# Cross attentions of a decoder: operations placed anew in every engine's order, and four of the eight transfers of the high query parts issued by GpSimd

## The chip, the cores and the metric

The kernel runs on one core of one Trainium2 chip. The metric is the device time of one execution in microseconds, from runs of the whole program. TensorE multiplies matrices and transposes, VectorE and ScalarE compute elementwise (and alone read TensorE's results out of PSUM), GpSimd computes on SBUF and issues transfers, SyncE only issues transfers. In the profile the engines are PE (its weight loads PEld), DVE, ACT, POOL and SP.

## The reference

Two decoder layers over x of 64 sequences, 128 tokens, 128 features, in float32. Each layer is a self attention (linear in layer 0, with rotary positions in layer 1), a cross attention to a context of 64 x 120 x 128, and a mixture of experts. All have a layer norm ahead and a residual sum behind. The change touches the two cross attentions:

```python
qh = (q @ Wq.T + bq).reshape(B, Sq, HEADS, HEAD_SIZE)     # 16 heads of 8
kh = (k @ Wk.T + bk).reshape(B, Sk, HEADS, HEAD_SIZE)
vh = (v @ Wv.T + bv).reshape(B, Sk, HEADS, HEAD_SIZE)
scores = jnp.einsum('bqhe,bkhe->bhqk', qh, kh) / jnp.sqrt(jnp.float32(E))
probs = jax.nn.softmax(scores, axis=-1)
attn = jnp.einsum('bhqk,bkhd->bqhd', probs, vh)
out = attn.reshape(B, Sq, E) @ Wo.T + bo
```

The second one adds the logarithm of an abundance per key to the scores. The kernel does this by multiplying the values, and the column of ones that gives the sum, by the abundance.

## The kernel before

x lies in SBUF for the whole program (x_sb). Six phases follow one another with a barrier between: linear attention (a, until about 524 us), cross attention (c, 525 to about 1003), experts, scrambled self attention (a, from about 1750), weighted cross attention (c, 2450 to about 2920), mixture of experts. One function, attention_phase, writes all four attentions; kind "cross" and "weighted" set its flag cross.

**A step** is two sequences (G = 2), so a phase has 32 steps. Queries and keys are split into a high part (rounded, by ScalarE in high_parts, L419) and a low part (the rest, by VectorE in low_parts, L565), so that one-pass matmuls give nearly float32 scores. The parts are laid out by transfers inside SBUF: q_hi and k_blocks for the plain scores, and q_blocks (high, high again, low, and a row of maxima) and k_stack (high, low, high, ones) for the transposed scores, each of them in two buffers by the step's parity.

The steps of the pipeline, with the names used below. *n* runs over 8 groups of four heads of one sequence:

- stats, rstd, norm: layer norm of the inputs (VectorE, ScalarE L378 and L381, VectorE); xnT: their transpose (TensorE L732); lnT: its copy (ScalarE L451)
- qk: query and key projection (TensorE L739, L743), high, low: their parts; v: value projection (TensorE L754), its copy with the bias (VectorE L581)
- scores n (TensorE L775) and max n (VectorE L607): each query's negative maximum
- maxT: transpose of the maxima (TensorE L725), its copy c_negmaxT (ScalarE L425), which a transfer puts into q_blocks (L265)
- scoresT n: transposed scores with the maximum subtracted (TensorE L788); exp n (ScalarE L457); values n: four value matmuls (TensorE L800), whose last column of each head is the sum
- for each sequence 0 and 1: take: copy of the attended rows out of PSUM, c_outT (ScalarE L390); outT: transpose (TensorE L705); division by the sum (VectorE L506, L509); attT: transpose (TensorE L710) and copy (VectorE L515); y: output projection (TensorE L714), added to x (VectorE L520)

out_ps is a single PSUM bank, so values 4 wait until take 0 is done, and values 0 of the next step until take 1 is. post, where outT, attT and y go, is a single bank too.

**What sets the order.** Each engine runs its own instructions in the order in which step(t) writes them, and waits on semaphores. step(t) runs over ten slots. Slot n holds one scores group of step t - 1 and, from slot 2, one scoresT group of step t - 2; further operations are tied to slots by hand. In a cross attention TensorE's order in one pass is, with the step's lag behind a slash:

```
before: scores0/1 xnT/0 values5/3 scores1/1 values6/3 attT0/3 scores2/1 scoresT0/2 values7/3 y0/3
        scores3/1 scoresT1/2 qk/0 scores4/1 scoresT2/2 values0/2 outT1/3 scores5/1 scoresT3/2 values1/2
        v/0 scores6/1 scoresT4/2 values2/2 attT1/3 scores7/1 scoresT5/2 values3/2 y1/3 scoresT6/2 maxT/1
        scoresT7/2 outT0/2 values4/2
```

run_steps (L203) writes out the first 5 steps and the last ones, and puts the rest into a loop of two steps a pass.

**Transfers.** SyncE issues per step, in this order: the maxima of t - 2 (place_maxima, 1), the high query parts of t - 1 twice over (place_q, L276, 8), the context of t + 1 (load_ctx, L248, 1), and q_hi and k_blocks of t (place_for_maxima, L292 and L295, 1 + 4). GpSimd's step (L317) adds the output bias to x (L323), waits until the transposed scores of t - 2 are done, issues k_stack (L335, 3) and the low query parts (L350, 4), waits for the values of t - 2 and copies the values of t into v_ext (L363 to L367). high_parts waits until all transfers of the same buffer two steps ago have landed (stack_high, stack_low, max_in).

## Time and profile before

| | |
|---|---|
| median of 3 runs | 3571.76 us (3571.15 to 3585.74) |
| the profiled execution | 3575.9 us, of which the profile's span is 3574.2 |
| busy over the span | PE 82%, PEld 47%, DVE 61%, ACT 48%, POOL 27% |
| granted TensorE clock | 0.886 of 2.4 GHz |
| transfers | 236.9 MB, 25.5% of the DMA engines' time from SyncE's queue, 10.8% from GpSimd's |
| DVE c_negmax L607 | x512, 650 ns each |
| ACT c_probs L457 | x512, 596 ns each |

Busy time of the whole span averages over six phases with different limits, so the two cross attentions have to be read by themselves. A matmul's row shows its start and a modelled duration; consecutive ones overlap, and what counts for the step is the distance between starts and the idle time in square brackets, with what ended it behind the arrow.

### The profile page before, as it was taken

What the parts mean: (1) busy time and instruction counts of PE and PEld (TensorE: products, weight loads), DVE (VectorE), ACT (ScalarE), POOL (GpSimd) and SP (SyncE); (2) the same over time, 40 slices, a digit from 0 to 9 for tenths busy, and PEclk for the clock granted to TensorE, in tenths of its full rate; (3) what the DMA queues carried; (4) which work ended last, traced back from release to release, by engine and by line L of the source; (5) the groups of instructions that cost most, each with busy time, mean ns of one, the idle gap of its engine ahead of it and who ended that gap; (6) DMA issues with size and microseconds to landing.
All of it is one profiled execution on the core that took longest, in us unless ns stands there. A gap on an engine that the chain in (4) does not pass through costs nothing. (4 is left out here: it accounts for less than half of the span.)

```text
span 3574.2 us, 72183 instructions
## 1 busy us (share of the span) xinstructions
PE 2929.1 (82%) x21120; PEld 1693.2 (47%) x21120; DVE 2177.0 (61%) x5591; ACT 1712.9 (48%) x3446; POOL 973.9 (27%) x1634
## 2 busy tenths in 40 slices
PE   4777767888849999999668887876888859999997
PEld 2444434454422222222134444443555538888887
DVE  5666665666646666666445555554666646666664
ACT  2222224455538888888534444443555533333332
POOL 4333323333300000000165656552434410000000
PEclk9888888999969999999877878776999969999999
DMA  4333323333336656666254445442434420000001
GB/s 90 50 53 53 53 43 82 85 83 84 80 72 124 120 117 118 117 117 118 54 63 59 63 61 62 59 62 51 88 86 87 88 60 1 1 0 0 0 0 48
DMA packets 240153, 236.93 MB, mean 66 GB/s; under 512 B 154190, under 2 KB 208976, under 8 KB 235700
## 3 DMA queue, kind: packets, MB, share of 16 engines
q1 hardware_dynamic: 197555, 169.75, 25.5%
q0 software_dynamic: 42496, 65.92, 10.8%
q8 instruction: 52, 0.85, 0.1%
q14 instruction: 50, 0.40, 0.0%
HBM read 84.65 MB, written 8.39 MB: 26 GB/s over the span
## 5 line engine op out<-in xcount | busy, mean ns | idle before, releaser
L1030 ACT ACTIVATE f_act_out<-f_hid 128x512 f32<-128x512 f32 x1024 | 529.0, 612 | 129.1 <-PE f_hid L1208 128.1
L607 DVE TENSOR_REDUCE c_negmax<-c_bank 128x4 f32<-128x480 f32 x512 | 332.7, 650 | 268.6 <-PE c_bank L775 268.2
L457 ACT ACTIVATE c_probs<-c_bank 120x512 f32<-120x512 f32 x512 | 305.3, 596 | 338.0 <-PE c_bank L788 336.4
L1414 ACT ACTIVATE f_silu<-f_bank 128x512 f32<-128x512 f32 x256 | 151.6, 598 | 351.8 <-PE f_bank L1541 351.6
L607 DVE TENSOR_REDUCE a_negmax<-a_bank 128x4 f32<-128x512 f32 x256 | 175.5, 686 | 228.8 <-PE a_bank L775 224.9
L1084 DVE SCALAR_TENSOR_TENSOR f_prod<-f_exp,f_b,f_spread 128x512 f32<-128x512 f32 x256 | 188.9, 750 | 201.5 <-PE f_exp L1216 184.7
L800 PE MATMUL a_bank<-a_probs,a_v_ext 128*32 128x128 f32 x4096 | 257.0, 340 | 64.7 <-ACT a_outT L390 56.2
L1216 PE MATMUL f_exp<-f_act_out,f_w 128*32 128x512 f32 x2048 | 291.5, 643 | 1.2 <-DVE f_prod L1084 1.1
L788 PE MATMUL a_bank<-stacks_q_blocks,stacks_k_stack 96*128 96x512 f32 (+1 forms) x512 | 270.6, 531 | 20.6 <-issue 9.8
L1208 PE MATMUL f_hid<-f_h_stack,f_w 50*128 50x512 f32 x1024 | 240.6, 503 | 55.3 <-ACT f_act_out L1030 54.8
L775 PE MATMUL c_bank<-stacks_k_blocks,stacks_q_hi 128*128 128x480 f32 x512 | 254.1, 498 | 21.3 <-DMA stacks_k_blocks<-c_k_parts 19.9
L457 ACT ACTIVATE a_probs<-a_bank 128x512 f32<-128x512 f32 x256 | 154.1, 602 | 241.0 <-PE a_bank L788 239.7
L800 PE MATMUL c_bank<-c_probs,c_v_ext 120*32 120x128 f32 x4096 | 222.3, 292 | 46.2 <-ACT c_outT L390 39.6
L1208 PEld LDWEIGHTS f_hid<-f_h_stack,f_w 50*128 50x128 f32 x1024 | 94.2, 193 | 341.4 <-ACT f_act_out L1030 310.0
L1511 DVE TENSOR_TENSOR f_h<-f_bank,f_silu 128x512 f32<-128x512 f32 x256 | 174.1, 689 | 130.5 <-ACT f_silu L1414 72.2
L1548 PEld LDWEIGHTS f_bank<-f_wd,f_h 128*128 128x128 f32 x2048 | 248.0, 191 | 9.9
L1548 PE MATMUL f_bank<-f_wd,f_h 128*128 128x128 f32 x2048 | 248.8, 275 | 0.0
L788 PE MATMUL c_bank<-stacks_q_blocks,stacks_k_stack 97*120 97x512 f32 x512 | 223.9, 440 | 19.3 <-DMA stacks_q_blocks<-c_negmaxT 18.4
L335 POOL DMA_DIRECT2D stacks_k_stack<-c_k_parts x192 | 108.9, 571 | 479.8 <-PE c_bank L788 450.9
L775 PE MATMUL a_bank<-stacks_k_blocks,stacks_q_hi 128*128 128x512 f32 x256 | 173.6, 679 | 68.3 <-DMA stacks_k_blocks<-a_k_parts 61.3
L339 POOL DMA_DIRECT2D a_k_placed<-a_k_parts x256 | 157.5, 622 | 259.2 <-DVE a_k_parts L565 259.2
L1539 PE MATMUL f_bank<-f_x_hi,f_w_hi 128*128 128x512 f32 x512 | 212.5, 415 | 0.0
(229 smaller groups left out, 5747.5 us busy)
## 6 DMA issues: line engine op xcount, KB each, us to landing
f_spread<-f_scratch SPq DMA_DIRECT2D x256, 256.0 KB, 8.4
stacks_k_stack<-c_k_parts POOLq DMA_DIRECT2D x192, 120.0 KB, 3.2
stacks_q_blocks<-a_q_parts SPq DMA_DIRECT2D x512, 32.0 KB
stacks_q_blocks<-c_q_parts SPq DMA_DIRECT2D x512, 32.0 KB
stacks_k_stack<-a_k_parts POOLq DMA_DIRECT2D x96, 128.0 KB, 4.2
f_h_stack<-f_h_parts SPq DMA_DIRECT2D x96, 128.0 KB, 13.8
stacks_q_blocks<-a_q_parts POOLq DMA_DIRECT2D x256, 32.0 KB, 4.5
stacks_q_hi<-c_q_parts SPq DMA_DIRECT2D x64, 128.0 KB
```

Source lines behind the costliest of these rows:

```text
L457: act.activation(probs[:keys, n, :], scoreT_ps[n % 2][:keys, :], ACT.Exp, scale=scale).then_inc(probs_ready, 1)
L607: dve.tensor_reduce(out=negmax[:, B.ring, :].rearrange("p (j q) -> p j q", j=4)[:, :, g * G + b], in_=score_ps[n % 2][:, 0:4 * keys].rearr ...
L775: pe.matmul(score_ps[n % 2][:, 0:4 * keys], head(q_hi[B.ring][:], g, b, SEQ), heads4(k_blocks[B.ring][:], g, b, keys), start=True, stop=Tr ...
L788: pe.matmul(scoreT_ps[n % 2][:keys, :], head(k_stack[C.ring][0:rows], g, b, keys), heads4(q_blocks[C.ring][0:rows], g, b, SEQ), start=True ...
L800: pe.matmul(out_ps[32 * j:32 * j + 32, g * SEQ:(g + 1) * SEQ], v_ext[:keys, s.ring, b, 4 * g + j, :], probs[:keys, n, j * SEQ:(j + 1) * SE ...
L1030: act.activation(act_out[:, k % 16, :], hid_ps[:, k % HID_BANKS, :], ACT.Gelu).then_inc(act_ready, 1)
L1084: dve.scalar_tensor_tensor(out=prod[:, u % 4, g, :], in0=exp_ps[:, g, :], scalar=b2[:, half:half + 1], in1=spread[s.ring][:, 4 * jj + 2 * ...
L1208: pe.matmul(hid_ps[:, (2 * n + g) % HID_BANKS, :], w1[at:at + ROWS, 128 * c:128 * c + 128], h_stack[s.ring][at:at + ROWS, row, :], start=T ...
L1216: pe.matmul(exp_ps[32 * i:32 * i + 32, g, :], w2[:, 4 * half + i, :], act_out[:, (8 * u + 2 * i + g) % 16, :], start=True, stop=True, tile ...
L1511: dve.tensor_tensor(h[:, n % 4, :], u_ps[n % 2][:], silu[:, n % 2, :], ALU.mult).then_inc(h_ready, 1)
L1539: pe.matmul(ps[:], w_hi[:, col:col + 128], x_h, start=True, stop=False)
L1548: last = pe.matmul(y_ps[e % 2][:, b * EMB:(b + 1) * EMB], h[:, 2 * (e % 2) + c, b * SEQ:(b + 1) * SEQ], wd[:, e, c, :], start=(c == 0), st ...
```

## The change

In the cross attentions each operation gets a place in a step of 200 slots (AT): place 465 means step t - 2, slot 65. The helper due(t, slot, at) gives the step whose operation is due. TensorE's order becomes:

```
after:  y1/4 scoresT7/3 scores0/1 values4/3 xnT/0 scores1/1 outT0/3 values5/3 qk/0 attT0/3 scores2/1
        values6/3 y0/3 scoresT0/2 scores3/1 values7/3 scoresT1/2 scores4/1 v/0 scoresT2/2 scores5/1
        values0/2 outT1/3 scoresT3/2 scores6/1 values1/2 scoresT4/2 scores7/1 values2/2 attT1/3
        scoresT5/2 values3/2 scoresT6/2 maxT/1
```

ScalarE's and VectorE's, before and after (y stands for the addition to x, out for the division):

```
ACT before: lnT/0 exp0/2 exp1/2 high/0 take1/3 exp2/2 exp3/2 exp4/2 rstd/-1 exp5/2 exp6/2 take0/2 maxT/1 exp7/2
ACT after:  exp7/3 high/0 rstd/-1 exp0/2 take1/3 exp1/2 exp2/2 exp3/2 exp4/2 exp5/2 maxT/1 take0/2 exp6/2 lnT/-1
DVE before: max0/1 out0/3 max1/1 attT0/3 max2/1 max3/1 y0/3 low/0 max4/1 max5/1 out1/3 stats/-1 max6/1
            attT1/3 v/0 max7/1 norm/-1 y1/3
DVE after:  max0/1 out0/3 max1/1 attT0/3 max2/1 low/0 max3/1 y0/3 max4/1 max5/1 out1/3 max6/1 max7/1
            attT1/3 norm/-1 stats/-2 y1/3 v/0
```

SyncE issues four high query transfers in place of eight, and the context's load comes last in its step. GpSimd's step becomes: k_stack of t - 1 (3), the other four high query transfers of t, the bias, v_ext, the low query parts of t (4). The linear and the scrambled attention are written through the same helper. The loop has one pass less, the steps in front begin at -3, the tail begins at step 29 in place of 31, and ends at 36 in place of 34. The bank table turns_of_bank replaces the positions by parity.

```diff
     if cross:
-        uses = [("unused", 0)] + uses
-    if scrambled:
-        uses += [("vback", 1)]
-    if not linear:
-        uses += [("maxT", 1)]
-    pos = {name: n for n, (name, _) in enumerate(uses)}
-    n_max, n_sp, n_pool, n_shift = (4, 8, 4, 4) if scrambled else (5, 8, 7, 1)
+        turns_of_bank = [[("q", 0), ("v", 0)], [("xnT", 0), ("k", 0), ("maxT", 1)]]
+    elif scrambled:
+        turns_of_bank = [[("xnT", 0), ("k", 0), ("vback", 1)], [("q", 0), ("v", 0), ("maxT", 1)]]
+    else:
+        turns_of_bank = [[("xnT", 0), ("k", 0)], [("q", 0), ("v", 0)]]
+    bank_of = {name: n for n, turns in enumerate(turns_of_bank) for name, _ in turns}
+    n_max, n_sp, n_pool, n_shift = (4, 8, 4, 4) if scrambled else (5, 8, 7, 1) if linear else (5, 4, 11, 1)

     ctx = ExitStack()
...

-        SLOTS = 10
-
-        AT = {"act_high": 3, "act_rstd": 6, "dve_low": 3, "dve_stats": 5, "dve_v": 6, "dve_norm": 7}
+        SLOTS = 200
+
+        if cross:
+            AT = {"pe_scores": 207, "pe_scoresT": 465, "pe_xnT": 22, "pe_outT0": 629, "pe_values": [510, 530, 550, 570, 610, 630, 650, 670],
+                "pe_attT0": 646, "pe_y0": 651, "pe_qk": 43, "pe_outT1": 712, "pe_v": 100, "pe_attT1": 764, "pe_y1": 801, "pe_maxT": 388,
+                "act_exp": 460, "act_high": 23, "act_take1": 661, "act_rstd": -176, "act_take0": 565, "act_maxT": 362, "act_lnT": -14,
+                "dve_max": 200, "dve_out0": 609, "dve_attT0": 627, "dve_y0": 664, "dve_low": 48, "dve_out1": 706, "dve_attT1": 742,
+                "dve_stats": -219, "dve_v": 185, "dve_norm": -30, "dve_y1": 783}
...
+                "dve_group_v": 332, "dve_norm": -47, "dve_group_k": 354, "dve_vback": 395, "dve_y1": 776}
         if linear:
-            AT.update({"act_high": 4, "dve_low": 5})
-
-        def values_slot(n):
-
-            return n + 4 if n < 4 else n + 5
+            AT.update({"act_high": 83, "dve_low": 109})

         def live(s):
             return not s.static or 0 <= s.off < steps_n

+        def due(t, slot, at):
+
+            s = t.back(at // SLOTS)
+            return s if at % SLOTS == slot and live(s) else None
+
+        def starts(t):
...

             lead = 5
-            loops = (steps_n - lead) // 2
-            for t in range(lead):
+            loops = (steps_n - lead - 2) // 2
+            for t in range(-3, lead):
                 body(Step(0, t))
             with eng.Fori(0, loops) as i:
                 for u in range(2):
                     body(Step(i, lead + u))
-            for t in range(lead + 2 * loops, steps_n + 3):
+            for t in range(lead + 2 * loops, steps_n + 5):
                 body(Step(0, t))
...
-                if cross:
-                    load_ctx(Step(0, 0))
-
...
-                    for rep in range(2):
+                    for rep in range(n_sp // 4):
                         for j in range(4):
...
-                    if not linear and live(t.back(2)):
-                        place_maxima(t.back(2))
-                    if live(t.back(1)):
-                        place_q(t.back(1))
-                    if cross and live(t.back(-1)):
-                        load_ctx(t.back(-1))
-                    if not linear and live(t):
-                        place_for_maxima(t)
+                    if cross:
+                        if live(t.back(2)):
+                            place_maxima(t.back(2))
+                        if live(t.back(1)):
+                            place_q(t.back(1))
+                        if live(t):
+                            place_for_maxima(t)
+                        if live(t.back(-1)):
+                            load_ctx(t.back(-1))
...
+
+                def place_high_queries(s):
+                    r = s.ring
+                    need(pool, scoresT_mm, s.back(1).count(8, 0))
+                    pool.wait_ge(qhi_ready, s.count(1, 1))
+                    pass_waits(pool)
+                    for j in range(4):
+                        pool.dma_start(raw_words(q_blocks[r][32 + 8 * j:40 + 8 * j, j, :]), rows_of(q_parts, r, 0, j)).then_inc(stack_low[r], 16)
+
...
+                def step(t):
+                    if cross:
+                        if live(t.back(1)):
+                            place_keys(t.back(1))
+                        if live(t):
+                            place_high_queries(t)
+                        if live(t):
+                            add_bias(t)
+                        if live(t):
+                            extend_values(t)
+                        if live(t):
+                            place_low_queries(t)
+                    elif live(t):
...
                     for slot in range(SLOTS):
-                        n = slot - 2
-                        if not linear and live(C) and n >= 0:
-                            act.wait_ge(scoresT_mm, C.count(8, n + 1))
-                            need(act, values_mm, C.count(32, 4 * n - 28))
-                            act.activation(probs[:keys, n, :], scoreT_ps[n % 2][:keys, :], ACT.Exp, scale=scale).then_inc(probs_ready, 1)
-                        if slot == 3 and linear and live(t):
-                            features(t)
-                        if slot == AT["act_high"] and live(t):
-                            high_parts(t)
-                        if slot == 3 and live(t.back(3)):
-                            take_out(t.back(3), 1)
-                        if slot == AT["act_rstd"] and live(t.back(-1)):
-                            rstd_of(t.back(-1))
-                        if slot == 8 and live(C):
-                            take_out(C, 0)
-                        if slot == 8 and not linear and live(t.back(1)):
...
                     for slot in range(SLOTS):
-                        if not linear and live(B) and slot < 8:
-                            scores(B, slot)
-                        if live(C) and slot >= 2:
-                            scores_transposed(C, slot - 2)
-                        if slot == 0 and live(t):
-                            transpose_inputs(t)
-                        if slot == 9 and live(C):
-                            transpose_out(C, 0)
                         for n in range(8):
-                            if slot == values_slot(n) and live(C):
-                                values(C, n)
-                            if slot == values_slot(n) - SLOTS and live(D):
```

## Rows read from the trace of the kernel before

**Rows 1.** By stretch: from:to, length, PE, PEld, DVE, ACT, POOL, PEclk, DMA share, GB/s

```profile
540.00:630.00 90.00, 71.08 (x541) 41.40 (x541) 52.59 (x140) 38.45 (x87) 31.35 (x62) 0.88 0.39 81
...
720.00:810.00 90.00, 78.09 (x691) 44.79 (x689) 57.49 (x165) 47.17 (x105) 33.66 (x66) 0.98 0.37 83
```

**Rows 2.** TensorE's waits at 575 to 965: waiter <- releaser: total us, times, longest

```profile
PE c_bank L705 <- ACT c_outT L390: 20.3, 28, 0.7
...
PE c_bank L800 <- ACT c_outT L390: 19.2, 26, 0.8
...
PE c_bank L788 <- DMA stacks_q_blocks<-c_negmaxT: 13.5, 14, 2.0
```

**Rows 3.** The same view at 2530 to 2880, second cross attention

```profile
PE c_bank L705 <- ACT c_outT L390: 20.1, 27, 0.8
...
PE c_bank L800 <- ACT c_outT L390: 19.6, 25, 0.8
```

**Rows 4.** Timeline, first and last key projections of both cross attentions: start, us, engine

```profile
534.34 1.01 PE L743 MATMUL c_bank<-c_ctxT,c_wk 128*128 128x240 f32 x2
...
963.60 0.57 PE L743 MATMUL c_bank<-c_ctxT,c_wk 128*128 128x240 f32 x2
...
2459.58 1.01 PE L743 MATMUL c_bank<-c_ctxT,c_wk 128*128 128x240 f32 x2
...
2869.47 0.57 PE L743 MATMUL c_bank<-c_ctxT,c_wk 128*128 128x240 f32 x2
```

**Rows 5.** Timeline of one step of the second cross attention: TensorE and ScalarE

```profile
2717.04 0.28 PE L725 MATMUL c_bank<-const_ident,c_negmax 128*32 128x128 f32 x1
...
2717.72 0.59 ACT L390 ACTIVATE c_outT<-c_bank 128x512 f32<-128x512 f32 x1
...
2718.20 0.25 ACT L425 ACTIVATE c_negmaxT<-c_bank 32x128 fp32r<-32x128 f32 x1
...
2718.36 0.65 PE L705 MATMUL c_bank<-const_ident,c_outT 128*128 128x128 f32 x4 [0.75 <-ACT c_outT L390]
...
2721.65 0.46 PE L788 MATMUL c_bank<-stacks_q_blocks,stacks_k_stack 97*120 97x512 f32 x1
...
2722.40 0.49 PE L714 MATMUL c_bank<-c_wo,c_attendedT 128*128 128x128 f32 x2
...
2723.17 0.60 PE L739 MATMUL c_bank<-c_lnT,c_wq 128*128 128x256 f32 x2
...
2723.83 0.55 PE L775 MATMUL c_bank<-stacks_k_blocks,stacks_q_hi 128*128 128x480 f32 x1
...
2725.39 0.43 PE L800 MATMUL c_bank<-c_probs,c_v_ext 120*32 120x128 f32 x8 [0.78 <-ACT c_outT L390]
```

**Rows 6.** The same view of a step of the first cross attention

```profile
709.24 0.25 ACT L425 ACTIVATE c_negmaxT<-c_bank 32x128 fp32r<-32x128 f32 x1
...
713.80 0.46 PE L788 MATMUL c_bank<-stacks_q_blocks,stacks_k_stack 97*120 97x512 f32 x1 [0.97 <-DMA stacks_q_blocks<-c_negmaxT]
```

**Rows 7.** Timeline of the second cross attention: the two issuing queues (SPq, POOL)

```profile
2713.65 2.86 SPq L295 DMA_DIRECT2D stacks_k_blocks<-c_k_parts  x4
...
2718.28 1.71 POOL L335 DMA_DIRECT2D stacks_k_stack<-c_k_parts  x3 [4.83 <-PE c_bank L788]
...
2719.29 5.76 SPq L276 DMA_DIRECT2D stacks_q_blocks<-c_q_parts  x8
...
2719.31 0.48 PE L775 MATMUL c_bank<-stacks_k_blocks,stacks_q_hi 128*128 128x480 f32 x1
...
2719.98 2.19 POOL L350 DMA_DIRECT2D stacks_q_blocks<-c_q_parts  x4
...
2722.83 0.75 POOL L363 TENSOR_TENSOR c_v_ext<-c_v_raw,const_abundance 120x128 f32<-120x128 f32 x2 [0.66 <-PE c_bank L800]
```

**Rows 8.** DMA issues: out<-in, engine, xcount, KB each, median us from issue to landing

```profile
stacks_k_stack<-c_k_parts POOLq DMA_DIRECT2D x192, 120.0 KB, 3.2
...
stacks_q_blocks<-a_q_parts POOLq DMA_DIRECT2D x256, 32.0 KB, 4.5
```

More of the change, by code:

```diff
@@ new lines, in step @@
+                        for n in range(8):
+                            s = due(t, slot, AT["dve_max"] + 20 * n)
+                            if s and not linear:
+                                maximum(s, n)
+                            if linear and (s := due(t, slot, AT["dve_mask"] + 20 * n)):
+                                mask(s, n)
+                        if s := due(t, slot, AT["dve_out0"]):
+                            normalise_out(s, 0)
+                        if s := due(t, slot, AT["dve_attT0"]):
+                            take_attended(s, 0)
@@ L664, in _ @@
+                        if scrambled and (s := due(t, slot, AT["dve_vback"])):
+                            take_values_back(s)
+                        if s := due(t, slot, AT["dve_y1"]):
+                            add_y(s, 1)
                 run_steps(dve, step)
@@ L742, in project_qk @@
                     take_bank("k", t)
-                    pe.matmul(misc[pos["k"] % 2][:, 0:kn], wk[:], (ctxT if cross else lnT)[:, r, :], start=True, stop=True).then_inc(k_mm, 1)
+                    pe.matmul(misc[bank_of["k"]][:, 0:kn], wk[:], (ctxT if cross else lnT)[:, r, :], start=True, stop=True).then_inc(k_mm, 1)
                 def project_v(t):
@@ new lines, in step @@
+                        for n in range(8):
+                            s = due(t, slot, AT["pe_scores"] + 20 * n)
+                            if s and not linear:
+                                scores(s, n)
+                            if s := due(t, slot, AT["pe_scoresT"] + 20 * n):
+                                scores_transposed(s, n)
+                            if s := due(t, slot, AT["pe_values"][n]):
+                                values(s, n)
+                        if s := due(t, slot, AT["pe_xnT"]):
+                            transpose_inputs(s)
@@ L838, in _ @@
+                        if s and not linear:
+                            transpose_maxima(s)
                 run_steps(pe, step)
```

351 lines of the change are left out of this document (193 added, 158 removed).

## The prediction

> **What bounds the kernel now.** I read four views in this order. First the busy times and granted clock by stretch [rows 1]: in the first cross attention TensorE is busy for 78 of 90 us with a granted clock of 0.98 of its 2.4 GHz, VectorE for 57 and ScalarE for 47. No other engine is near full, so TensorE's instruction order is what matters there. Then TensorE's own waits inside both cross attentions. In 390 us of the first [rows 2] it idles 20.3 us before the transpose of the attended rows (L705) and 19.2 us before value matmuls (L800), both for ScalarE's copy c_outT, and 13.5 us before the transposed scores (L788) for the transfer of the maxima. In 350 us of the second [rows 3] the first two are there again, 20.1 and 19.6 us, and the third is gone.
>
> Third, the step time. The key projection (L743) comes once a step. From its first to its last instance, 31 steps apart, pass 963.60 - 534.34 = 429.3 us in the first cross attention and 2869.47 - 2459.58 = 409.9 us in the second [rows 4], so 13.85 and 13.22 us a step. Fourth, one step in order of time [rows 5]: it shows where the waits come from. After the transpose of the maxima (L725 at 2717.04) ScalarE still has an exponential and the copy of out (L390 at 2717.72) ahead of it, copies the maxima at 2718.20, and TensorE has stood 0.75 us before L705, which wants that copy of out at once. 7 us later the second copy holds a value matmul for 0.78 us. The two together are 1.53 of the 13.22 us. So TensorE has 11.7 us of work to issue per step, over 35 groups (8 scores, 8 transposed scores, 8 value groups, 11 others), 0.33 us each; that is the floor, and everything above it is waiting. I place things in the new order by that mean.
>
> **The change, part by part.** In the linear and the scrambled attention I listed each engine's operations of a steady step from both texts: same operations, same order, same bank before same bank. Only the edges of their loops differ (one loop pass less, two more steps written out, empty steps ahead of the first). I take 0 for it; no operation that computes is added or removed. No row shows such an edge by itself; -2 and +2 us are bounds of my choice, half a microsecond for each of the four loops.
>
> In the cross attentions the operations are the same too; the order isn't. (1) *outT0 against its copy.* Before, TensorE goes last scoresT, outT0, values 4. Now it goes maxima transpose, y1, last scoresT, scores 0, values 4, input transpose, scores 1, outT0, while ScalarE copies the maxima first and then out. The copy takes 0.59 us, with the copy of the maxima (0.25) ahead of it [rows 5]. It ends some 1.1 to 1.2 us after the transpose. TensorE first wants it for values 4, behind three groups, so at about 1.0 us; the wait of 0.75 us shrinks to 0 to 0.3. (2) *take1 against values 0.* Before, the query and key parts (two ScalarE instructions) stood between exponential 1 and the copy. Now they are done before exponential 0, and the copy stands before exponential 1, one slot pair after values 7. Values 0 come five groups after values 7. The wait of 0.78 us goes; bounds 0 and 0.3. (3) *The maxima's transfer.* From L725 to the first transposed scores pass 2721.65 - 2717.04 = 4.61 us in the second cross attention, of which 0.75 is the wait at L705, so 3.86 of work. The new order puts both output projections (at most 0.49 each) and the query and key projections (2723.83 - 2723.17 = 0.66) between the two [rows 5]: 4.5 to 5.5 us, and 14 groups by the mean are 4.7. The transfer is ready earlier, since ScalarE's copy starts at once and not 1.16 us after the transpose. In a step of the first cross attention that waits, the copy started at 709.24 and the scores went on at 713.80 [rows 6]: 4.6 us from copy to scores, which after a copy at +0.4 is +5.0. So that wait goes to 0 to 0.5 us in the first, and stays 0 in the second.
>
> (4) *Eight transfers of the high parts become four on SP.* Eight take SP 5.76 us (0.72 each), four key blocks 2.88 [rows 7]. SP gives up 2.9 us of its queue. Nothing waits for that in a steady step today; it pays for bringing the projections forward: the projections are the ninth and tenth group after the maxima transpose, the parts follow at about 4.6 us, and the last key block is issued at about 8.1, wanted at one step plus 0.7. Today it is issued by 2713.65 + 2.88 = 2716.53, and the scores that want it begin at 2719.31 without a wait [rows 7]: 2.8 us are enough. The new order leaves 11.95 + 0.7 - 8.1 = 4.5. Without that cover the first scores of the step would wait. The context's load moves behind the key blocks, to about 8.5, and the key projection reads it at 11.95 + 3.3 = 15.3: 6.8 us for 120 KB, where the keys' 120 KB take 3.2 [rows 8]; no row shows a landing of its own, and I take 0. (5) *GpSimd's queue.* It now waits for the transposed scores, then issues four high transfers, adds the bias, waits for values 7 of that step, extends the values, issues four low ones (2.19 us) and three of the keys (1.71 us). It used to be seven issues with a step to spare (the bias still has two: its first reader is the addition of y three steps on). Who waits: the transposed scores of that step, and ScalarE's next high parts into the same buffer, two steps on. Values 7 now end about 5.8 + 0.9 = 6.7 us after the maxima transpose (5.8 is 2722.83 - 2717.04, where GpSimd takes them up [rows 5, 7]). Adding 1.0 (0.75 and the copy of the row of ones), 2.2 and 1.7 gives 11.6; the last transfer lands 3.2 us after the start of its issue [rows 8], at 14.2. ScalarE wants the buffer when the query projection is out, at about one step + 3.0 + 0.6 = 15.5. It holds with 1.3 us to spare. With 4.5 us, what GpSimd's transfers take in the linear attention [rows 8], it holds exactly. So 0 for it, and this is the tightest chain of the new order. (6) *VectorE*: 57.5 of 90 us [rows 1] are 8.9 us a step. In a step of 11.9 that is 75%, and its new places (low parts two slots earlier, statistics two steps ahead) leave no operation wanted right after it is made.
>
> Here a rule speaks against the change. The trace shows a GpSimd issue at 0.55 to 0.57 us whichever VectorE instruction runs beside it [rows 7]. The Trainium skill (SBUF — State Buffer, Who interferes with whom) says that descriptors written by GpSimd can be held up by a VectorE copy or tensor_scalar with both operands in SBUF. One such pair a step, the normalisation, is here. Estimated by its duration in this trace it could hold GpSimd's queue by under 0.6 us, less than the 1.3 to spare; by the rule as by the row the sum stays.
>
> Sum: 11.7 us of work and 0.0 to 0.5 us left of waits, taken as 11.95 us. First cross attention: 31 x 11.95 = 370.5, with 3 us more for its first steps (a choice between 0 and 6: the granted clock of that stretch is 0.88 [rows 1]), so 373.5 against 429.3: -56. Second: 370.5 against 409.9: -39. The pipeline is a quarter step deeper at its end, twice: +3. Together -92. The profiled execution took 3575.9 us (span 3574.2), 4 above the median of 3571.8; I take the difference from the median: 3480.
>
> **The rivals.** *A: a wait survives.* Each of the three is about 0.75 us. If one stays, a step is about 12.7 us: 397 and 394 against 429.3 and 409.9, so -32 and -16, +3: -45, or 3526. For it speaks that values 4 want the copy of out within tenths of a microsecond of its end, and that ScalarE now stands still for the input transpose between exponentials 6 and 7. Against it, that each of them has work of at least its own length put in between. *B: the waits only move.* TensorE's order isn't the limit but a loop through VectorE (maximum to next scores), and the step stays at 13: 3555 to 3575. Against it, VectorE idles over a third of its time. This is also the case in which the change does not do what it says. *C, slower: GpSimd's queue becomes the bound.* The place is (5): its last key transfer lands too late for ScalarE's high parts. The price is one for one: a step is 11.9 + (landing - 4.5). It decides at 5.9 us, where a step is as long as the second attention's now; at 7 us it would be 14.4: 446 and 446 against 429.3 and 409.9, +53, with +3 for the end: 3628. For it, eleven issues in place of seven, in a fixed order behind two waits. Against it, the 3.2 us measured, with the same bytes moved as before. *D: all waits vanish and the lowered clock too*: 11.72 a step is -66 and -47: 3462.
>
> **How the numbers follow.** The sum with leftovers of 0 to 0.5 us a step (3465 to 3500): 0.56. D: 0.05. A, 3500 to 3545: 0.23. B: 0.08. C: 0.08. The likeliest is 3480. The range 3455 to 3540 holds the first three, 0.82 or so. About 0.5% (18 us) is what a measurement of this kernel can tell from no change; faster by more means under 3554: 0.86. Within: 0.06 (most of B). Slower: 0.08, from C.
>
> **What would show it.** L743 coming every 11.8 to 12.2 us in both attentions. TensorE's waits for c_outT under 10 us in each stretch where they were 40. No wait for the maxima's transfer over 0.5 us. SP waiting longer for the maxima, by about what it gave up. GpSimd waiting 2 us a step for transposed scores and not 7 to 8. Wrong if ScalarE's high parts wait on a transfer (C), if TensorE waits on c_negmax (B), or if the linear and scrambled attentions change by more than 2 us each.

## The result, and the profile after

The changed kernel takes 3416.7 us (median of 4 runs, 3412.4 to 3420.8), against 3572.8 for the kernel before: a ratio of 0.9555, 95% interval 0.9529 to 0.9582. That is 156 us less where 92 were forecast, and below the low end of the range (3455). The profiled execution spans 3417.9 us against 3574.2.

From the first transfer of weights of each phase (SyncE's load of c_wq in an attention) to that of the next, the phases changed by +3.0 (linear attention), **-85.7** (first cross attention, 482.0 to 396.3), 0.0 (experts), -1.1 (scrambled attention), **-71.6** (second cross attention, 469.1 to 397.5), and -0.8 us (mixture and end). So the whole gain lies where the change is. The linear attention's 3 us are not the change's for certain: in the profiles of the experiments below this phase takes 496.0 to 499.4 us, against 497.3 before and 500.3 here.

The stretches of 90 us inside the two cross attentions (columns as in [rows 1]):

```profile
720.00:810.00 90.00, 86.36 (x822) 51.48 (x820) 72.10 (x196) 57.16 (x123) 56.52 (x108) 1.00 0.38 100
...
2520.00:2610.00 90.00, 87.13 (x812) 52.22 (x811) 71.81 (x194) 57.68 (x125) 59.81 (x118) 0.98 0.38 102
```

TensorE is busy for 86 to 87 of 90 us where it was busy for 78 [rows 1], and VectorE for 72 where it was 57. The granted clock is as it was. GpSimd works for 56 to 60 us, with its eleven issues counted.

TensorE's waits over 340 us of the first cross attention (waiter, releaser, total, times, longest), to be set beside [rows 2]:

```profile
PE c_bank L861 <- ACT c_outT L446: 6.9, 29, 0.3
...
PE c_bank L849 <- DMA stacks_k_stack<-c_k_parts: 2.0, 2, 1.6
...
PE c_bank L836 <- DMA stacks_k_blocks<-c_k_parts: 0.6, 1, 0.6
```

The wait of the transposes (L766, before L705) for the copy of out is gone, that of the value matmuls fell to 0.25 us a step, the wait for the maxima's transfer is gone. A new one is there twice, for the keys in k_stack.

The first and the last key projections (L804, before L743) of both cross attentions, beside [rows 4]:

```profile
536.89 1.01 PE L804 MATMUL c_bank<-c_ctxT,c_wk 128*128 128x240 f32 x2
...
888.09 0.57 PE L804 MATMUL c_bank<-c_ctxT,c_wk 128*128 128x240 f32 x2
...
2375.61 1.01 PE L804 MATMUL c_bank<-c_ctxT,c_wk 128*128 128x240 f32 x2
...
2727.87 0.57 PE L804 MATMUL c_bank<-c_ctxT,c_wk 128*128 128x240 f32 x2
```

31 steps take 351.2 and 352.3 us, where they took 429.3 and 409.9: -78 and -58. The other 22 us of the two phases' gain lie ahead of the first and behind the last key projection, mostly behind: from the last one to the next phase it was 43.7 and 50.5 us and is 36.4 and 36.6.

One step of the first cross attention around the transpose of the maxima, TensorE and ScalarE by time, beside [rows 5]:

```profile
711.60 0.27 PE L786 MATMUL c_bank<-const_ident,c_negmax 128*32 128x128 f32 x1
...
711.98 0.27 ACT L481 ACTIVATE c_negmaxT<-c_bank 32x128 fp32r<-32x128 f32 x1 [0.29 <-PE c_bank L786]
...
712.16 0.59 ACT L446 ACTIVATE c_outT<-c_bank 128x512 f32<-128x512 f32 x1
...
712.16 0.38 PE L836 MATMUL c_bank<-stacks_k_blocks,stacks_q_hi 128*128 128x480 f32 x1
...
712.80 0.43 PE L861 MATMUL c_bank<-c_probs,c_v_ext 120*32 120x128 f32 x8 [0.26 <-ACT c_outT L446]
...
722.93 0.27 PE L786 MATMUL c_bank<-const_ident,c_negmax 128*32 128x128 f32 x1
```

ScalarE copies the maxima 0.38 us after the transpose began (before: 1.16), and the copy of out runs from 712.16 to 712.75. TensorE puts y1, the last scoresT and scores 0 in between and needs the copy for values 4 at 712.80. The next transpose of the maxima is at 722.93: a step is 11.33 us. It is so in both cross attentions, for 21 of 31 distances in the first.

Behind the last key projection, the second cross attention before and after (30 us up to the end of the phase; the third last column is the granted clock):

```profile
2885.00:2915.00 30.00, 26.59 (x180) 13.94 (x178) 7.58 (x22) 11.21 (x21) 0.00 (x0) 0.53 0.00 1
```

```profile
2733.00:2763.00 30.00, 25.49 (x262) 13.45 (x260) 13.87 (x39) 15.09 (x29) 9.97 (x20) 0.99 0.16 45
```

Before, this stretch ran near the lower of the two clock levels (0.53 of 2.4 GHz), now near the upper (0.99). Over the whole end, from the last key projection to the next phase, the granted clock was 0.67 before (50.5 us) and is 0.97 (36.6 us).

### The profile page after: what moved, and what is told of

It reads as the page before. It is cut to its first block and busy times, and to the rows that moved or that the text cites. A ratio compares the mean times of both kernels' runs of the same rounds, so it can differ in the third digit from the quotient of the medians.

```text
span 3417.9 us, 71787 instructions
## 1 busy us (share of the span) xinstructions
PE 2878.8 (84%) x21120; PEld 1678.6 (49%) x21120; DVE 2199.5 (64%) x5591; ACT 1723.4 (50%) x3446; POOL 1115.2 (33%) x1890
## 3 DMA queue, kind: packets, MB, share of 16 engines
q0 software_dynamic: 50688, 74.36, 11.5%
## 5 line engine op out<-in xcount | busy, mean ns | idle before, releaser
L849 PE MATMUL c_bank<-stacks_q_blocks,stacks_k_stack 97*120 97x512 f32 x512 | 247.5, 484 | 4.9 <-DMA stacks_k_stack<-c_k_parts 4.9
L836 PE MATMUL c_bank<-stacks_k_blocks,stacks_q_hi 128*128 128x480 f32 x512 | 212.6, 416 | 12.3 <-DMA stacks_k_blocks<-c_k_parts 10.6
L861 PEld LDWEIGHTS a_bank<-a_probs,a_v_ext 128*32 128x32 f32 x4096 | 97.2, 124 | 239.1 <-issue 147.0
```

The source lines that it names most:

```text
L836: pe.matmul(score_ps[n % 2][:, 0:4 * keys], head(q_hi[B.ring][:], g, b, SEQ), heads4(k_blocks[B.ring][:], g, b, keys), start=True, stop=Tr ...
L849: pe.matmul(scoreT_ps[n % 2][:keys, :], head(k_stack[C.ring][0:rows], g, b, keys), heads4(q_blocks[C.ring][0:rows], g, b, SEQ), start=True ...
L861: pe.matmul(out_ps[32 * j:32 * j + 32, g * SEQ:(g + 1) * SEQ], v_ext[:keys, s.ring, b, 4 * g + j, :], probs[:keys, n, j * SEQ:(j + 1) * SE ...
```

## The experiments

All are compared with runs of the kernel before on the same chip. The step columns are distances of the key projection in the profiled execution; "steps" is the time of the 31 distances, first and second cross attention, "end" the time from the last key projection to the next phase, and "clock" the granted clock in that end.

| kernel | places | transfers | ratio to before (95%) | steps, us | end, us | clock |
|---|---|---|---|---|---|---|
| before | old | old | 1 | 429.3, 409.9 | 43.7, 50.5 | 0.82, 0.67 |
| e14_before_loop_edges | old | old | 0.9954 (0.9939 to 0.9969) | 415.3, 412.6 | 52.1, 50.9 | 0.62, 0.63 |
| e1_old_all | old | old | 0.9941 (0.9920 to 0.9962) | 415.6, 413.0 | 51.4, 50.1 | 0.62, 0.67 |
| e2_old_places | old | new | 0.9871 (0.9852 to 0.9890) | 405.2, 400.5 | 45.0, 41.8 | 0.75, 0.90 |
| e3_old_transfers | new | old | 0.9714 (0.9688 to 0.9741) | 377.4, 381.8 | 36.8, 37.3 | 0.95, 0.97 |
| after | new | new | 0.9555 (0.9529 to 0.9582) | 351.2, 352.3 | 36.4, 36.6 | 0.97, 0.97 |
| e4_keys_early | new | keys 5 us earlier | 0.9620 (0.9601 to 0.9640) | 362.0, 363.6 | 36.7, 37.0 | 0.96, 0.97 |
| e11_low_before_values | new | keys 2 us earlier | 0.9587 (0.9563 to 0.9610) | 357.0, 355.3 | 37.7, 37.9 | 0.92, 0.93 |
| e5_values4_behind | values 4 later | new | 0.9542 (0.9519 to 0.9565) | 347.3, 349.3 | 36.9, 37.3 | 0.94, 0.95 |
| e7_take0_first | take 0 earlier | new | 0.9539 (0.9515 to 0.9563) | 343.1, 343.0 | 37.1, 37.2 | 0.93, 0.94 |
| e15_take0_and_later_values | take 0 earlier | keys 1 us earlier | 0.9521 (0.9497 to 0.9546) | 340.7, 343.4 | 41.8, 38.0 | 0.79, 0.93 |

The end's length goes with its clock, also where the instructions are the same: the kernel before and e14 have the same 284 matmul rows there, in 43.7 us at 0.82 and in 52.1 us at 0.62; e7 and e15 have the same 307 rows, in 37.1 us at 0.93 and in 41.8 at 0.79.

### Undoing the parts: e1, e2, e3

e1_old_all writes the old places and the old transfers in the changed kernel's text:

```diff
-        if cross:
-            AT = {"pe_scores": 207, "pe_scoresT": 465, ...}
-        else:
-            AT = {"pe_scores": 200, "pe_scoresT": 441, ...}
+        AT = {"pe_scores": 200, "pe_scoresT": 441, ...}
...
-    n_max, n_sp, n_pool, n_shift = ... else (5, 4, 11, 1)
+    n_max, n_sp, n_pool, n_shift = ... else (5, 8, 7, 1)
...
+                        if live(t.back(-1)):
+                            load_ctx(t.back(-1))
                         if live(t):
                             place_for_maxima(t)
-                        if live(t.back(-1)):
-                            load_ctx(t.back(-1))
```

GpSimd's calls in a step, which stand one below the other in the text, are then:

```
after: place_keys(t-1), place_high_queries(t), add_bias(t), extend_values(t), place_low_queries(t)
e1:    add_bias(t), place_keys(t), place_low_queries(t), extend_values(t)
```

> The changed kernel's text with the old places of the three engines' operations and the old transfers (eight on SyncE, seven on GpSimd, each in the old order). Only what the change does outside the cross attentions' order is left: the loop's edges and the helper. If the edges cost nothing: 3570 to 3577 us, ratio to before within 0.2%. If they carry part of the gain or of a loss: outside that, and the linear attention longer by the 3 us seen in the changed kernel.

Measured: 3555.6 us (3550.5 to 3563.5), 0.9941. My expectation of nothing was wrong: 20 us come with the loops' edges and the helper. The linear attention (496.8 us) is not longer, so its 3 us in the changed kernel didn't come with them.

e2_old_places takes only the first part of the edit (old places, new transfers), e3_old_transfers only the others (new places, old transfers).

> Old places on TensorE, VectorE and ScalarE, new transfers (four high ones on GpSimd, new order of both queues). Theory (the order of the engines makes the gain, the transfers only supply slack): 3555 to 3575 us, the waits for c_outT unchanged at 0.75 and 0.78 us a step. Rival (SyncE's queue was the limit): 3500 or less, a step under 12.5 us.

Measured: 3532.0 us, 0.9871, or 24 us below e1. Neither side fits fully. The theory's waits are there (16.1 and 15.6 us of waiting for c_outT over 290 us of the first cross attention, 15.3 and 14.9 in e1) and the steady step hardly moved (13.05 and 13.25 in turn, from 13.25). The gain lies at both ends: the first two distances of the first cross attention are 10.73 and 10.86 us where they are 13.20 and 13.13 in e1, and the end is 6 to 8 us shorter. In those first steps TensorE has little to do and stands for the key blocks' transfer, in e1 (first line) and less in e2:

```profile
555.27 0.77 PE L828 MATMUL c_bank<-stacks_k_blocks,stacks_q_hi 128*128 128x480 f32 x1 [3.07 <-DMA stacks_k_blocks<-c_k_parts]
```

```profile
549.92 0.49 PE L830 MATMUL c_bank<-stacks_k_blocks,stacks_q_hi 128*128 128x480 f32 x1 [1.11 <-DMA stacks_k_blocks<-c_k_parts]
```

It isn't SyncE's queue that is shorter there: SyncE issues the blocks as soon as the parts are ready in both. The blocks land sooner, 5.1 and 4.6 us behind the end of their issue in e1 and 2.6 and 2.5 in e2, which is nearly all of the 2.5 and 2.3 us. In e1 the three transfers of the keys into k_stack are issued beside the blocks, in e2 behind their landing; e4 and e13 below test that in the steady step.

> New places, old transfers (eight and seven). Theory that the places alone carry the gain: 3417 to 3425 us. My own reckoning of the key blocks says otherwise: with eight high transfers and the context ahead, the last key block is issued at about 11.3 us after the maxima transpose and is wanted at 12.0 with 2.8 us to land, so a step is about 13 us and the time 3510 to 3540, with TensorE waiting for stacks_k_blocks about 1.7 us a step.

Measured: 3479.7 us, 0.9714, 76 us below e1. Here my reckoning of the key blocks told the direction and a part of the size. TensorE's wait in 340 us of the first cross attention:

```profile
PE c_bank L834 <- DMA stacks_k_blocks<-c_k_parts: 22.8, 23, 3.1
```

It waits for the key blocks in 23 of 30 steps, by 1 us and not 1.7, and steps go 11.5 and 12.6 in turn, not 13. Here it is SyncE's queue: in the step with the wait of 1.39 us the eight high transfers and the context's load are done at 710.37, the blocks are issued from 711.27 to 714.12, 4 us behind their parts, and land by 716.13. So from e1 the transfers alone give 24 us, the places alone 76, both together 139 by the medians (25, 81 and 138 by the ratios): some 32 to 39 us come only when both are done, since the new places ask for the key blocks earlier than the old transfers can have them there. The ends are 36.8 and 37.3 us at a clock of 0.95 and 0.97, so it is the new places that hold the clock up there; the transfers alone (e2) get 0.75 and 0.90.

### Where the loop ends: e14

In e1 the first cross attention had lost its alternation of 13.2 and 14.4 us. e14 is the kernel before with one line changed:

```diff
-            loops = (steps_n - lead) // 2
+            loops = (steps_n - lead - 2) // 2
```

> The kernel before with one change: the loop runs one pass less, and the two steps are written out behind it. The kernel with old places and old transfers in the new text was 20 us faster than the kernel before, where I expected nothing. If that comes from where the loop ends: 3550 to 3563, and the first cross attention without its every-second-step wait for the maxima's transfer. If it comes from something else (the steps in front, the start of the phases, the text of the waits): 3569 to 3577 and the alternation of 13.2 and 14.4 us stays.

Measured: 3564.0 us (3556.4 to 3569.4), 0.9954, interval 0.9939 to 0.9969. The wait for the maxima's transfer over the same stretch as [rows 2]:

```profile
PE c_bank L788 <- DMA stacks_q_blocks<-c_negmaxT: 4.4, 4, 2.3
```

It was 13.5 us, 14 times. The steps of the first cross attention are 13.25 us each from the sixth on, so the 31 take 14 us less. The end of that phase takes 8.4 us more, however, at a clock of 0.62 where it was 0.82, so that this execution as a whole is only 9 us shorter: 6.0 in the first cross attention, -3.0 in the second, and 4.3 in the scrambled attention, whose loop the line shortens too (though that phase takes 671 to 681 us among the kernels that share the changed kernel's text for it, so that 4 us there may be chance). So one line that touches no step of the loop is worth 0.3 to 0.6% here, and most of e1's 0.6% is explained by it. Why the transfer of the maxima lands later in every second step in one kernel and not in the other stays open: the steady instructions are the same.

### A single wait taken away: e9 and e7

e9 is e1 with ScalarE's copy of out for sequence 1 ahead of the query and key parts (in e1 all attentions share one table of places, so that the linear and the scrambled one get it too); e7 is the changed kernel with the copy for sequence 0 ahead of the copy of the maxima:

```diff
-                "act_take1": 664,      (e9, on e1)
+                "act_take1": 662,
...
-                "act_take0": 565,      (e7, on the changed kernel)
+                "act_take0": 561,
```

> The kernel with old places and old transfers, and one place changed: ScalarE's copy of out (take 1) ahead of the query and key parts, 0.9 us earlier. That takes away the wait of 0.78 us before values 0 and nothing else. If the idle time that the profile puts before a matmul is the whole wait, the steady step of the second cross attention goes from 13.25 to 12.47 us. If part of the wait lies under the modelled end of the matmul before it, it goes to 12.3 to 12.4.

Measured: one run of 3516.0 us, 40 below e1, and steady steps of 12.87 us in the second cross attention. Neither number of mine: 0.78 us of waiting went and the step gave only 0.38. TensorE's waits there over 300 us:

```profile
PE c_bank L758 <- ACT c_outT L438: 11.7, 24, 0.5
...
PE c_bank L778 <- DVE c_negmax L660: 5.2, 23, 0.3
...
PE c_bank L841 <- DMA stacks_q_blocks<-c_negmaxT: 4.0, 14, 0.5
```

The value matmuls' wait for the copy is gone, but TensorE now waits 0.23 us at the transpose of the maxima for VectorE (5.2 us, 23 times) and 0.29 in 14 steps for the maxima's transfer. In e1 these stood at 0.3 us in all in such a stretch. They had been hidden behind the wait that I removed. So in the old order the waits aren't a sum; behind each stood the next. My expectation also forgot that the edit reaches the scrambled attention: in the profiles it takes 653.5 us where e1 takes 670.8, so 17 us of the run's gain are not the cross attentions'.

> The changed kernel with ScalarE's copy of out (take 0) ahead of the copy of the maxima. If the wait before values 4 is set by that copy alone, it goes and a step is 11.0 to 11.1 us, 3398 to 3405. The maxima's transfer then starts about 0.3 to 0.5 us later; if it has less to spare than that, TensorE waits before the first transposed scores and the time is 3415 to 3435.

Measured: 3408.2 us (3403.0 to 3411.6), 0.9539, and the wait for c_outT is gone. Two neighbouring key projections:

```profile
709.55 0.57 PE L804 MATMUL c_bank<-c_ctxT,c_wk 128*128 128x240 f32 x2
...
720.56 0.57 PE L804 MATMUL c_bank<-c_ctxT,c_wk 128*128 128x240 f32 x2
```

A step is 11.00 us (11.01 between these two), so 0.33 less than in the changed kernel, although the profile had shown 0.25 us of idle time there. The maxima's transfer had that much to spare. The other 0.08 us show where part of my forecast's error lies. In the kernel before, these rows show it (second cross attention; L725, L705 and the waiting L800 follow at 2717.04, 2718.36 and 2725.39 [rows 5]):

```profile
2716.64 0.47 PE L788 MATMUL c_bank<-stacks_q_blocks,stacks_k_stack 97*120 97x512 f32 x1
...
2717.12 0.49 PE L788 MATMUL c_bank<-stacks_q_blocks,stacks_k_stack 97*120 97x512 f32 x1
...
2724.23 0.39 PE L788 MATMUL c_bank<-stacks_q_blocks,stacks_k_stack 97*120 97x512 f32 x1
...
2726.46 0.40 PE L788 MATMUL c_bank<-stacks_q_blocks,stacks_k_stack 97*120 97x512 f32 x1
...
2726.79 0.43 PE L800 MATMUL c_bank<-c_probs,c_v_ext 120*32 120x128 f32 x8
```

From an ordinary transposed scores group to the value matmuls behind it are 2726.79 - 2726.46 = 0.33 us. In front of the waiting one there are 2725.39 - 2724.23 = 1.16, so it waits 0.83, where the row says 0.78; in front of L705 there are 1.24, so up to 0.91, where it says 0.75. A matmul's row is longer (0.39 to 0.49) than the distance to the next one, and the profile counts idle time only from the row's end. The Trainium skill says the same of the row (Perfetto Trace Analysis, Per-engine timelines): the end of a TensorE row is an estimate from the instruction's size, not a measurement. The trace agrees: the last two rows above overlap by 0.07 us.

There are such pieces also where the profile shows hardly any idle time. From the last but one transposed scores to the transpose of the maxima pass 2717.04 - 2716.64 = 0.40 us here and 0.45 in the mean of 20 steady steps; in e7 it is 0.33:

```profile
717.08 0.49 PE L849 MATMUL c_bank<-stacks_q_blocks,stacks_k_stack 97*120 97x512 f32 x1
...
717.41 0.27 PE L786 MATMUL c_bank<-const_ident,c_negmax 128*32 128x128 f32 x1
```

### Using the rest: e5

```diff
-                "pe_values": [510, 530, 550, 570, 610, ...
+                "pe_values": [510, 530, 550, 570, 623, ...
```

GpSimd's queue is as in the changed kernel.

> The changed kernel with values 4 one place later on TensorE, behind the transpose of the inputs, so that the copy of out has 0.19 us more. Today TensorE stands 0.25 to 0.32 us a step before values 4 for that copy. If that wait is the only one left in a step: 0.19 us a step less, 11.14 us, 12 us in all, 3403 to 3409. If the transpose of the inputs is then waited for instead, or ScalarE's copy of it comes too late for its exponentials: no change, 3415 to 3420.

Measured: 3410.0 us (3405.1 to 3411.0), 0.9542, steps of 11.16 us: 0.17 us a step less, close to the 0.19 by which values 4 come later. Its interval overlaps with the changed kernel's; the steps do not.

### GpSimd's queue: e4, e11, e13, e15

The few long steps of the changed kernel (12.10 and 14.67 us in the first cross attention, 14.21 and 13.39 in the second, 9 us above 11.33 in all) are the chain that I had called the tightest. GpSimd's queue and then ScalarE around the longest of them:

```profile
797.81 1.64 POOL L376 DMA_DIRECT2D stacks_q_blocks<-c_q_parts  x3 [0.18 <-issue]
...
802.25 0.54 POOL L376 DMA_DIRECT2D stacks_q_blocks<-c_q_parts  x1 [2.81 <-issue]
...
803.40 0.58 POOL L356 DMA_DIRECT2D stacks_k_stack<-c_k_parts  x1 [0.61 <-PE c_bank L849]
...
809.01 0.47 ACT L475 ACTIVATE c_q_parts<-c_bank,c_bq 128x256 fp32r<-128x256 f32 x1 [3.85 <-DMA stacks_k_stack<-c_k_parts]
```

Between its third and its fourth low query transfer GpSimd stands for 2.81 us, with nothing that the profile names. The keys follow late, and ScalarE's query part, which overwrites their source two steps on, waits 3.85 us for them to land. The same pause is in the kernel before, where nobody waited for it:

```profile
797.29 0.55 POOL L335 DMA_DIRECT2D stacks_k_stack<-c_k_parts  x1 [2.84 <-issue]
```

It follows the count of issues and not time. In all thirteen traces, with seven issues a step or eleven and old places or new, it stands ahead of the 129th transfer that GpSimd issues in the first cross attention; and in those with eleven it comes again 121 issues later, where seven a step make only 224 in the phase.

e4 and e11 issue the keys earlier. GpSimd's calls in a step:

```
after: place_keys(t-1), place_high_queries(t), add_bias(t), extend_values(t), place_low_queries(t)
e4:    place_high_queries(t), place_low_queries(t), place_keys(t), add_bias(t), extend_values(t)
e11:   place_keys(t-1), place_high_queries(t), place_low_queries(t), add_bias(t), extend_values(t)
```

> The changed kernel with GpSimd's step in another order: high queries, low queries, keys of the same step, then the bias and the values. The keys are issued some 5 us earlier. If the few long steps (12.1 to 14.7 us, four in all) come from the keys landing late for ScalarE's high parts: they vanish and the time falls by 6 to 10 us to about 3408 to 3411. If they come from something else they stay and the time is 3415 to 3418; if 360 KB of keys in flight beside the maxima's transfer delay it, a wait for negmaxT appears and the time rises by up to 0.5 us a step, 30 us.

Measured: 3440.5 us, 0.9620, 24 us slower than the changed kernel. The long steps did go, though GpSimd's pauses are all there (the first cross attention's at 677.93 and 807.32), yet the wait that appeared isn't the one I had named:

```profile
PE c_bank L836 <- DMA stacks_k_blocks<-c_k_parts: 11.5, 13, 1.2
```

It is the key blocks again: 0.9 us in every second or third step, and steps go 11.3 and 12.4.

> The changed kernel with GpSimd's low query transfers ahead of the bias and the values, so that the keys are issued about 2.2 us earlier, but still behind the values. If the four long steps come from late keys and the loss of the run with early keys comes from 360 KB in flight beside the key blocks: the long steps go and, as the key blocks are issued by then, little is lost, 3406 to 3415. If any earlier transfer of GpSimd's delays the key blocks: 3425 to 3440, with waits for stacks_k_blocks.

Measured: 3425.5 us, 0.9587: the long steps are gone and steps go 11.35 and 12.0 in turn. Its rival was right at its lower end: 2 us earlier is already too early.

e13 tells what is moved from the instructions that move it. It is e4 with two of three key transfers cut to one row in the cross attentions; 62 of k_stack's rows are left out, so its transposed scores are other numbers:

```diff
+                            rows_n = 1 if cross and rep < 2 else 32
-                            pool.dma_start(raw_words(k_stack[r][32 * rep:32 * rep + 32, :4 * kn]), raw_words(k_parts[:, r, part, :]))
+                            pool.dma_start(raw_words(k_stack[r][32 * rep:32 * rep + rows_n, :4 * kn]), raw_words(k_parts[0:4 * rows_n, r, part, :]))
```

> The kernel with early keys, but in the cross attentions two of the three key transfers into k_stack carry one row in place of 32 (the same number of instructions; k_stack then lacks 62 of its rows, so the transposed scores are other numbers). If the bytes of the keys in flight delay the key blocks: the waits for stacks_k_blocks fall from about 10 to under 3 us a stretch and no step alternates between 11.3 and 12.4; time 3405 to 3415. If it is the mere presence or the issue of those transfers: the alternation stays, 3435 to 3445.

Measured: one run of 3416.4 us. TensorE's waits in 340 us of the first cross attention, all of them:

```profile
PE c_bank L862 <- ACT c_outT L447: 6.8, 28, 0.3
...
PE c_bank L772 <- DVE c_attended L572: 0.3, 1, 0.3
```

No wait for key blocks, no long step, 11.33 us throughout from the fifth step on. The three issues take GpSimd 1.65 us as they do in e4 (1.68). So it is the 240 KB of keys beside the key blocks in flight, not their issue, that cost e4 its 24 us, and the late place of the keys in the changed kernel is worth that much. Bytes and the number of rows fell together here, so the two aren't told apart.

e15 takes take 0 from e7 and a place between. GpSimd's calls in a step are

```
e15:   place_high_queries(t), add_bias(t), place_low_queries(t), place_keys(t), extend_values(t)
```

and in place_low_queries stands:

```diff
+                    if cross:
+                        need(pool, values_mm, s.back(1).count(32, 0))
```

> Take 0 ahead of the copy of the maxima as before, and GpSimd extends the values behind the low queries and the keys, but waits for the same value matmuls ahead of the low queries. The keys are then issued 0.7 us earlier in the first and 1.1 us in the second cross attention, still behind the key blocks' issue. If the long steps are set by the keys' landing: each of them is shorter by that, 3 to 5 us in all, 3403 to 3406, steady steps 11.00. If the key blocks are already hurt by that: steps alternate above 11.0 and the time is 3412 to 3425.

Measured: 3406.2 us (3401.4 to 3411.0), 0.9521. Steady steps of 11.00 us. The long step of the first cross attention is 12.6 us where it was 14.7, but the one of the second is 14.3 where it was 12.6; the ratio lies within e7's interval. A gain of e15 over e7 isn't shown. Both beat the kernel before by 4.6 to 4.8% and the changed kernel by some 0.2 to 0.3% by their medians, with intervals that overlap.

## Why the prediction was right and wrong

**Direction and place: right.** The gain is in the cross attentions, the three waits went as described, the maxima's transfer arrives in time, and little moved elsewhere: the linear attention's 3 us are above the 2 that I allowed it, but it takes 496.0 to 499.4 us in the other kernels, so they aren't shown to be the change's. SyncE's queue paid for bringing the projections forward as (4) said: without it, e3 waits for the key blocks.

**The size: wrong by 64 us**, in three terms that missed to the same side.

- *The floor of 11.7 us* ("TensorE has 11.7 us of work to issue per step; that is the floor, and everything above it is waiting"). The changed kernel's step is 11.33 with 0.33 us of waiting still in it, and 11.00 without (e7). 13.22 less the two idle times was not the work, as part of the waits lies under the rows' ends. From start to start the two stops are 0.83 and up to 0.91 us, 0.2 more than the 1.53 that I subtracted. Three more places of a steady step of the kernel before are 0.08 to 0.12 us longer than the same distance elsewhere, with at most 0.05 of it shown as idle: ahead of the transpose of the maxima (0.45 for 0.33), ahead of the first transposed scores (0.41 for 0.30) and of attT0 (0.44 for 0.36). That makes 0.3. The last 0.2 us down to 11.0 are in no wait that I can name: what TensorE needs from one group's start to the next depends on which two follow each other, and the order is new (the transpose of the inputs takes 0.31 us ahead of value matmuls and 0.19 ahead of scores). Which pairs are cheap was not tested by itself. The first two of the three places are those at which e9's waits for VectorE and for the maxima's transfer stand; in the old order only this much of them counted, the rest was hidden behind the two stops. I had then added 0.25 us of leftover waits, where 0.33 remained. In 62 distances the step's error of 0.62 us is 38 of the 64 us.
- *The first steps and the ends.* The ends make 24 of the 64 us; the first steps and the four long ones nearly cancel. I took 11.95 us for the first steps as well, plus 3 us for the lowered clock, and +3 for a deeper pipeline. The first two distances are 10.07 and 8.87 us in the first cross attention (12.94 and 13.12 before), as there the landing of the key blocks is the pace and TensorE's work isn't (e2), which the argument for the steady step had hidden from me. And the phases' ends got shorter by 7 and 14 us, although they hold more work (307 matmul rows for 284), as the deeper pipeline said. In the second the last 30 us ran near the lower clock level before and near the upper now. The new places alone bring that (e3: 0.95 and 0.97, 36.8 and 37.3 us), the new transfers alone only a part (e2: 0.75 and 0.90, 45.0 and 41.8 us). Which of the places does it was not tested.
- *"I take 0" for the loops' edges*, with bounds of 2 us. e14 shows 0.46% for one of these edges alone. It took away the alternation in the first cross attention that I had priced, as the third wait, to the new order. Thus part of what I had rightly counted as going has another cause than the one I gave. To the 64 us it adds little: within the two cross attentions that edge is worth 3 us net in its profiled execution.

**Rivals.** A (one wait survives) did not come in the form given: one of 0.33 us was left, not 0.75. B is out. C, the bound by GpSimd's queue, is real but rare: it strikes when GpSimd pauses for 2.8 us, and costs 9 us in all. I had read this chain with 1.3 us to spare at a landing of 3.2 us and had not seen the pause, which was in the trace of the kernel before at 797.29. D (3462) was the nearest, and had 0.05.

The other signs: GpSimd waits 2.0 us a step for the transposed scores, as forecast, before the second half of the high queries:

```profile
POOL stacks_q_blocks L384 <- PE c_bank L849: 56.0, 28, 5.3
```

The rule weighed in the forecast, on descriptors of GpSimd's held up by VectorE, showed nothing: four issues take 2.17 to 2.21 us in the changed kernel as they took 2.19 before [rows 7], although the normalisation now runs beside the keys' issue: the 57 issues of the two cross attentions that overlap with it take 0.55 us in the mean and 0.59 at most.

## What to carry to other kernels

Take the work of a step from the distances between the starts of instructions that wait for nothing, not from the step's length less the idle time that the profile shows; and expect further waits behind each one that is removed. Judge the steady loop, the filling of the pipeline and its emptying apart, as each had another limit here. When an order is changed, ask for each transfer when it is wanted and what else is in flight then: bringing the keys forward by 5 us to protect one rare wait cost 24 us through the transfers beside them, and the places and the transfers together gave 32 to 39 us more than the sum of the two alone. And read the granted clock of a phase's sparse end by itself: here the same instructions took 43.7 us or 52.1.

## What the runs showed of the hardware that I had not expected

- GpSimd stops for 2.8 us between two issues of one series, with no releaser named, at a fixed count of its issues: ahead of the 129th of the first cross attention in every trace (797.29 before, 676.89 after, 670.29 in e15), and again 121 issues later with eleven issues a step (802.25, 792.73). The steady instructions give no reason for it; its cause wasn't looked for.
- One loop pass written out made the kernel 0.46% faster (0.31 to 0.61%) with the same steady instructions, and the landing of one transfer alternated between steps in one of the two kernels and not in the other.
- The same 284 matmul rows at the end of a phase took 43.7 us at a granted clock of 0.82 and 52.1 us at 0.62 (the kernel before and e14).
- 360 KB of transfers inside SBUF beside another of 120 KB made the latter land later: 4.7 us behind the end of its issue in e4 (713.10 to 717.76), where within 3.5 is in time in the changed kernel. TensorE waited up to 1.2 us for it. The DMA engines were busy for 0.56 of that stretch in e4 and for 0.38 in the changed kernel, at 99 and 100 GB/s.
